# A set-up in another order: W1 is asked for only after the filter's Hankel copies

## What was changed

The rows move from W1's buffer to those of the router's weights, U and V (`wgc`, `ut`, `vg`), two pieces in each; these three now wait for their rows, with the stores counted by two semaphores. The GpSimd queue asks for the first x tile after four units of wmod, and for all eight W1 blocks in one go once both Hankel copies have landed. On TensorE the transposes of the first x tile come behind unit 13 (before: behind unit 3), units 14 to 19 run ahead of the tables, and unit 20 stands between the two convolutions. VectorE takes the first tile's layernorm behind the filter; ScalarE's rows and copies follow the new order. The gate gb and its broadcast move into the first tile.

```diff
@@ -149,8 +149,8 @@
     xsf = xs.ap().rearrange("p a b -> p (a b)")
     w2f = w2r.ap().bitcast(F32).rearrange("p a b c -> p (a b c)")
     wm_st = [w2f[:, 0:2048], w2f[:, 2048:4096], xsf[:, 2048:4096], xsf[:, 4096:6144]]
-    w1f = w1t.ap().bitcast(F32).rearrange("p a b c -> p a (b c)")
-    modr = [w1f[0:4, p // 2 % 2, E * (p % 2):E * (p % 2 + 1)] for p in range(6)]
+    rowf = [b.ap().bitcast(F32).rearrange("p a b -> p (a b)") for b in (wgc, ut, vg)]
+    modr = [rowf[p // 2][0:4, E * (p % 2):E * (p % 2 + 1)] for p in range(6)]
     gambc = tmp[:]
     rbr = hls[0:1, 0, :]
     junk = qsb.ap().bitcast(BF16)
...
@@ -205,10 +205,10 @@
         sp.dma_start(out=cin[:], in_=ch[:]).then_inc(S["c_d"], 16)
         for i in range(24):
             wmod_load(sp, i)
-        row_store(sp, 0, 2, "gate_ga")
-        row_store(sp, 2, 3, "row_cb")
-        row_store(sp, 1, 4, "row_sb")
-        row_store(sp, 3, 5, "gate_gb")
+        row_store(sp, 0, 2, "gate_ga", "rows_d")
+        row_store(sp, 2, 3, "row_cb", "rows_d")
+        row_store(sp, 1, 4, "row_sb", "rows_e")
+        row_store(sp, 3, 5, "gate_gb", "rows_e")
         for t in range(NT):
             if t:
                 z_transpose(sp, t)
@@ -222,7 +222,8 @@
                 if w == 1 and 0 < t and t + 1 < NT:
                     h2_transpose(sp, t + 1)
                 if w == 1 and t == TPB - 2:
-                    sp.wait_ge(S["rows_d"], 64)
+                    sp.wait_ge(S["rows_d"], 32)
+                    sp.wait_ge(S["rows_e"], 32)
                     bc_load(sp, 1, 0, "bcga_d")
                     bc_load(sp, 1, 1, "bcsb_d")
                     bc_load(sp, 1, 2, "bccb_d")
@@ -242,9 +243,9 @@
             sp.wait_ge(S["wm_used"], i - 3)
         sp.dma_start(out=wm_st[i % 4], in_=wmodh[i]).then_inc(S[f"wm_d{i % 4}"], 16)
 
-    def row_store(sp, kind, piece, ready):
+    def row_store(sp, kind, piece, ready, done):
         sp.wait_ge(S[ready], 1)
-        sp.dma_start(out=AP(bcs_h, kind * 4 * E, [[E, 4], [1, E]]), in_=modr[piece]).then_inc(S["rows_d"], 16)
+        sp.dma_start(out=AP(bcs_h, kind * 4 * E, [[E, 4], [1, E]]), in_=modr[piece]).then_inc(S[done], 16)
 
     def bc_load(eng, b, kind, done):
         slot_of = (0, 3, 2, 1)[kind]
@@ -287,30 +288,30 @@
 
 
     def gpsimd_program(pool):
+        pool.dma_start(out=welf, in_=welh.rearrange("p c j -> p (c j)")).then_inc(S["wel_d"], 16)
+        pool.dma_start(out=wlef, in_=wleh[:]).then_inc(S["wle_d"], 16)
+        pool.wait_ge(S["wm_used"], 4)
         x_load(pool, 0)
         pool.dma_start(out=ht_sb[:], in_=hth[:]).then_inc(S["ht_d"], 16)
-        pool.dma_start(out=welf, in_=welh.rearrange("p c j -> p (c j)")).then_inc(S["wel_d"], 16)
-        pool.dma_start(out=wlef, in_=wleh[:]).then_inc(S["wle_d"], 16)
         pool.dma_start(out=lnbc[:], in_=lnbh[:]).then_inc(S["lnb_d"], 16)
-        for q in range(4):
-            pool.wait_ge(S["wm_used"], 4 * q + 4)
+        pool.wait_ge(S["ccst_d"], 16)
+        pool.wait_ge(S["nnst_d"], 16)
+        for q in range(8):
             w1_load(pool, q)
-        pool.wait_ge(S["wm_used"], 20)
-        w1_load(pool, 4)
-        w1_load(pool, 5)
         pool.wait_ge(S["wm_used"], 24)
         x_load(pool, 1)
         for l in range(4):
             w2_cast_load(pool, l)
+        pool.wait_ge(S["sacol_mm"], 1)
+        pool.wait_ge(S["dvec_c"], 1)
         pool.dma_start(out=wgc.ap().rearrange("p c j -> p (c j)"), in_=rwh[:]).then_inc(S["rw_d"], 16)
+        pool.wait_ge(S["rows_d"], 32)
+        pool.wait_ge(S["bc_mm"], 2)
         pool.dma_start(out=ut.ap().rearrange("p c j -> p (c j)"), in_=uh[:]).then_inc(S["ut_d"], 16)
+        pool.wait_ge(S["rows_e"], 32)
+        pool.wait_ge(S["bc_mm"], 4)
         pool.dma_start(out=vg.ap().rearrange("p k d -> p (k d)"), in_=vh[:]).then_inc(S["v_d"], 16)
-        pool.wait_ge(S["gate_gb"], 1)
         pool.dma_start(out=gambc, in_=AP(gamh, 0, [[0, 128], [1, E]])).then_inc(S["gam_d"], 16)
-        pool.wait_ge(S["rows_d"], 64)
-        pool.wait_ge(S["bc_mm"], 4)
-        w1_load(pool, 6)
-        w1_load(pool, 7)
         x_load(pool, 2)
         for l in range(4, 16):
             w2_cast_load(pool, l)
@@ -384,7 +385,12 @@
             pe_dyn(pe, t)
 
     def pe_first(pe):
-        for p in range(8):
+        for p in range(4):
+            pe_w1(pe, 0, p)
+        pe.wait_ge(S["gate_gb"], 1)
+        pe.wait_ge(S["bcsb_c"], 2)
+        pe_bcast(pe, 5, 4)
+        for p in range(4, 8):
             pe_w1(pe, 0, p)
         pe_w2(pe, 0, 0)
         pe_h1(pe, 1)
@@ -435,19 +441,19 @@
 
     def pe_setup(pe):
         pe.wait_ge(S["silu"], 1)
-        pe_wmod(pe, 0)
+        for i in range(8):
+            pe_unit(pe, i)
         pe.wait_ge(S["cst_d"], 112)
-        pe_h1(pe, 0)
-        pe_wmod(pe, 1)
-        pe.wait_ge(S["h1_c"], 2)
         pe.wait_ge(S["row_sa"], 1)
         pe.wait_ge(S["row_ca"], 1)
         for k in range(16):
             mm = pe.transpose(psap[:, 0, 4 * k:4 * (k + 1)], modr[k // 8][:, 128 * (k % 8):128 * (k % 8 + 1)], i4[:, 0:4])
         mm.then_inc(S["sacol_mm"], 1)
-        pe_wmod(pe, 2)
+        for i in range(8, 11):
+            pe_unit(pe, i)
         pe.wait_ge(S["dvec_c"], 1)
         pe.matmul(psap[0:32, 1, 0:4], onef[0:1, 0:32], d0[0:1, 36:40], start=True, stop=True).then_inc(S["dbc_mm"], 1)
+        pe_unit(pe, 11)
         pe.wait_ge(S["frfi_c"], 1)
         pe.matmul(psap[0:32, 2, 0:64], dft[:, 0:32], tabs[:, 0:64], start=True, stop=False)
         pe.matmul(psap[0:32, 2, 0:64], dft[:, 32:64], tabs[:, 64:128], start=False, stop=True).then_inc(S["a_mm"], 1)
@@ -456,32 +462,33 @@
         pe.matmul(psap[0:32, 3, 0:32], tabs[:, 64:96], dft[:, 96:128], start=False, stop=True)
         pe.matmul(psap[0:32, 3, 32:64], tabs[:, 128:160], dft[:, 64:96], start=True, stop=False)
         pe.matmul(psap[0:32, 3, 32:64], tabs[:, 160:192], dft[:, 96:128], start=False, stop=True).then_inc(S["w_mm"], 1)
-        pe_wmod(pe, 3)
+        pe_unit(pe, 12)
+        pe_unit(pe, 13)
+        pe.wait_ge(S["sacol_c"], 1)
+        pe_h1(pe, 0)
+        for i in range(14, 20):
+            pe_unit(pe, i)
         pe_tables(pe)
         pe.wait_ge(S["gate_ga"], 1)
         pe_bcast(pe, 2, 2)
-        pe_unit(pe, 16)
         pe_lat(pe, 0)
-        pe_unit(pe, 17)
-        pe_syn(pe, 0)
-        pe_ws(pe, 0)
-        pe_unit(pe, 18)
-        pe_conv(pe, 0, 0)
-        pe_unit(pe, 19)
-        pe_conv(pe, 0, 1)
         pe.wait_ge(S["row_cb"], 1)
         pe.wait_ge(S["bcga_c"], 2)
         pe_bcast(pe, 3, 2)
+        pe_syn(pe, 0)
         pe.wait_ge(S["row_sb"], 1)
         pe_bcast(pe, 4, 4)
-        pe_wmod(pe, 5)
+        pe_ws(pe, 0)
+        pe_conv(pe, 0, 0)
+        pe_unit(pe, 20)
+        pe_conv(pe, 0, 1)
+        for i in range(21, 24):
+            pe_unit(pe, i)
         pe_h2(pe, 0)
-        pe.wait_ge(S["gate_gb"], 1)
-        pe_bcast(pe, 5, 4)
 
     def pe_tables(pe):
         pe.wait_ge(S["wels_c"], 1)
-        pe.wait_ge(S["sacol_c"], 1)
+        pe.wait_ge(S["h1_c"], 2)
         pe.wait_ge(S["ccst_d"], 16)
         pe.wait_ge(S["nnst_d"], 16)
         for c in range(4):
@@ -509,18 +516,10 @@
         pe.matmul(psap[:, bank, :], i4[:, 4:132], modr[piece][:, 0:512], start=True, stop=True)
         pe.matmul(psap[:, bank + 1, :], i4[:, 4:132], modr[piece][:, 512:1024], start=True, stop=True).then_inc(S["bc_mm"], 1)
 
-    def pe_wmod(pe, piece):
-        if piece in (2, 4):
-            pe.wait_ge(S["row_sa" if piece == 2 else "row_ga"], 1)
-        if piece in (3, 5):
-            pe.wait_ge(S["row_ca" if piece == 3 else "row_cb"], 1)
-        for u in range(4):
-            pe_unit(pe, 4 * piece + u)
-
     def pe_unit(pe, i):
         piece, u = i // 4, i % 4
-        if i == 16:
-            pe.wait_ge(S["row_ga"], 1)
+        if u == 0 and piece >= 2:
+            pe.wait_ge(S[("row_sa", "row_ca", "row_ga", "row_cb")[piece - 2]], 1)
         pe.wait_ge(S[f"wm_d{i % 4}"], 16 * (i // 4 + 1))
         for j in range(2):
             for h in range(2):
@@ -821,6 +820,8 @@
             v.scalar_tensor_tensor(h2k[:, g, :], tmp[:], rst[:, 1, g:g + 1], bcg[:, 3, :],
                                    ALU.mult, ALU.add).then_inc(S["h2_c"], 1)
             v.drain()
+        if n == 0:
+            v_gate(v, 5, "row_gb", "gate_gb")
         v_moments(v, 2, lambda g: h2k[:, g, :])
 
     def v_clip(v, n, g):
@@ -878,7 +879,6 @@
         v.memset(oneb[:], 1.0)
         v.memset(onef[:], 1.0)
         v.drain().then_inc(S["cst_c"], 1)
-        v_norm1(v, 0)
         v_x00(v)
         v_wel(v)
         v_wle(v)
@@ -886,6 +886,7 @@
         v.wait_ge(S["sacol_mm"], 1)
         v.tensor_copy(sacol.ap().rearrange("p a b -> p (a b)"), psap[:, 0, 0:64]).then_inc(S["sacol_c"], 1)
         v_filter(v)
+        v_norm1(v, 0)
         v_uv(v, 0)
         v_gate(v, 2, "row_ga", "gate_ga")
         v_tables(v)
@@ -895,7 +896,6 @@
         v_x2(v, 0, 0)
         v_x2(v, 0, 1)
         v_h2(v, 0)
```

(20 more changed lines are left out.)

## What the kernel has to compute

```python
mod = (silu(c) @ wmod).reshape(16, 6, 1, 1024)          # sa, ca, ga, sb, cb, gb
ga, gb = gate(ga), gate(gb)                             # sign times max(|.|, 0.25)
h = layernorm(x) * (1 + ca) + sa
# D: one number from h[0, 0, :]; filt = wave_filter(D, 1024), the same for all tokens
x1 = ifft(fft(h) * filt).real
bits = x1 @ W_el + b_el > 0;  corrected = golay(bits)
x = x + ga * (x1 + corrected @ W_le + b_le)
h = layernorm(x) * (1 + cb) + sb                        # x: (16, 2048, 1024)
static = gelu(h @ W1.T) @ W2.T                          # 1024 -> 4096 -> 1024
dyn = top-8 routing of h over 512 neurons with U, V, gamma
return x + gb * (static + dyn)
```

## The kernel as it stood

| | |
|---|---|
| time before, median of 3 runs | 1402.09 us (1400.32 to 1403.78) |
| the profiled execution's own time | 1399.81 us |
| its span, slowest core | 1398.8 us (cores: 1370.2 to 1398.8) |
| TensorE (PE) busy | 1306.3 us, 93% |
| VectorE (DVE) busy | 762.5 us, 55% |
| ScalarE (ACT) busy | 311.0 us, 22% |
| DMA moved | 236.39 MB, mean 169 GB/s |
| PE busy, first 8 of 40 slices, in tenths | 6 7 5 9 8 8 6 7 |
| DMA busy, first 8 of 40 slices, in tenths | 8 9 9 5 8 9 9 6 |

### One profiled run, no edit

One profiled execution on the slowest core, in us unless ns is written; L12 is line 12 of the kernel. 1 busy time (PEld: TensorE's weight loads), 2 busy tenths in 40 slices (PEclk: granted clock), 3 DMA queues, 4 the chain that ended last, 5 costly groups with the idle time before them and its releaser, 6 DMA issues.

```text
span 1398.8 us, 21660 instructions; the slowest of 8 cores (1370.2 to 1398.8 us)
## 1 busy us (share of the span) xinstructions
PE 1306.3 (93%) x7773; PEld 747.1 (53%) x7773; DVE 762.5 (55%) x1747; ACT 311.0 (22%) x463; POOL 51.7 (4%) x100
## 2 busy tenths in 40 slices
PE   6759886789999999999979999999999999999997
PEld 1112443356565656565646665665656565656574
DVE  3323524776666665666555757565655665665421
ACT  1101241221212122222203121212121222213220
POOL 1000200000000000000000000000000000000000
PEclk9978898989999999999989999999999999999999
DMA  8995899635646463756466465656465757573544
GB/s 280 264 230 153 160 197 220 160 124 130 193 114 210 121 203 129 211 129 211 128 150 175 146 187 130 203 127 187 126 204 125 209 128 211 129 208 102 166 135 144
DMA packets 131067, 236.39 MB, mean 169 GB/s; under 512 B 82467, under 2 KB 82775, under 8 KB 126482
## 3 DMA queue, kind: packets, MB, share of 16 engines
q1 hardware_dynamic: 116528, 180.20, 45.0%
q0 software_dynamic: 13536, 54.21, 16.6%
q10 hardware_dynamic: 898, 0.59, 0.2%
HBM read 211.05 MB, written 25.24 MB: 169 GB/s over the span
## 4 chain that ended last, share of the span: by engine, by line
PE 79%; DMA 12%; DVE 4%; DVEq 1%; issue 1%; SPq 1%; ACT 1%; POOL 0%; ACTq 0%; POOLq 0%
PE ps L634 29%; PE ps L654 29%; DMA w2r<-W2T 4%; PE ps L527 4%; PE ps L669 3%; PE ps L615 3%; PE ps L612 3%; DMA xs<-wmod 3%; PE ps L587 2%; PE ps L584 2%; DMA w2r<-w2bf_scr 2%; DMA w2bf_scr<-w2r 1%; DMA h2k<-ext_scr 1%; PE ps L559 1%; DMA ext_scr<-zt 1%
## 5 line engine op out<-in xcount | busy, mean ns | idle before, releaser
L654 PE MATMUL ps<-w2r,hid 128*128 128x512 bf16 x2048 | 460.4, 383 | 28.7 <-DMA w2r<-W2T 18.0
L634 PE MATMUL ps<-h2t,w1t 128*128 128x256 bf16 x4096 | 465.1, 274 | 0.2 <-ACT hid L1212 0.2
L634 PEld LDWEIGHTS ps<-h2t,w1t 128*128 128x128 bf16 x4096 | 398.1, 98 | 63.2 <-issue 8.5
L654 PEld LDWEIGHTS ps<-w2r,hid 128*128 128x128 bf16 x2048 | 200.1, 99 | 273.8 <-issue 45.5
L1212 ACT ACTIVATE hid<-ps 128x512 bf16<-128x512 f32 x256 | 152.7, 597 | 406.0 <-PE ps L634 405.5
L794 DVE TENSOR_TENSOR tmp<-ps,qsb 128x512 f32<-128x512 f32 x32 | 22.1, 692 | 167.0 <-ACT qsb L1188 166.9
L768 DVE TENSOR_SCALAR h1t<-h1t,sacol 128x256 bf16<-128x256 bf16 x128 | 34.3, 343 | 127.3 <-DMA h1t<-xnb 127.3
L741 DVE BATCH_NORM_STATS2 st<-xs 128x6 f32<-128x512 f32 x128 | 79.1, 681 | 22.8 <-DMA xs<-x 18.4
L868 DVE TENSOR_TENSOR tmp<-ps,bcg 128x512 f32<-128x512 f32 x64 | 41.2, 686 | 55.7 <-PE ps L669 53.0
L1194 ACT ACTIVATE hls<-ps 128x512 f32<-128x512 f32 x32 | 19.1, 597 | 222.4 <-PE ps L615 222.4
L612 PE MATMUL ps<-wgc,h2t 128*128 128x512 bf16 x256 | 62.0, 386 | 1.5 <-ACT h2t L1094 1.5
(11 more groups left out here) (197 smaller groups left out, 884.8 us busy)
## 6 DMA issues: line engine op xcount, KB each, us to landing
w2r<-w2bf_scr SPq DMA_DIRECT2D x240, 512.0 KB, 4.5
xs<-x POOLq DMA_DIRECT2D x32, 512.0 KB, 7.2
out<-xs POOLq DMA_DIRECT2D x32, 512.0 KB, 3.0
w2r<-wmod SPq DMA_DIRECT2D x12, 1024.0 KB, 12.0
xs<-wmod SPq DMA_DIRECT2D x12, 1024.0 KB, 15.4
w1t<-W1T POOLq DMA_DIRECT2D x8, 1024.0 KB, 16.1
w2r<-W2T POOLq DMA_DIRECT2D x16, 512.0 KB, 12.8
w2bf_scr<-w2r SPq DMA_DIRECT2D x16, 512.0 KB, 8.8
```

What stands on the lines that cost most here:

```text
L634: mm = pe.matmul(psap[:, 2 + p % 2, T * j:T * (j + 1)], w1t[:, grp, c, o:o + 128], h2t[:, t % 2, c, :], start=(c == 0), stop=(c == 7))
L654: mm = pe.matmul(bout[g][h], hid[:, w % 2, 2 * i + j, 128 * g:128 * (g + 1)], w2r[:, k % 4, j, 512 * h:512 * (h + 1)], start=(w == 0 and i ...
```

## On the chip

The kernel now needs 1.3% less time.

| | before | after |
|---|---|---|
| time, median | 1402.24 us (1400.32 to 1403.78) | 1383.92 us (1382.22 to 1386.14) |
| ratio, 95% interval | | 0.9871 (0.985 to 0.9892) |
| span of the profiled execution, slowest core | 1398.8 us | 1381.2 us |
| spans of the eight cores | 1370.2 to 1398.8 us | 1368.3 to 1381.2 us |

The change makes the kernel 1.3% faster, 18.3 us. On another chip, with another set of runs, the ratio was 0.9852 (0.9817 to 0.9887). Some executions fall into a slower state, in which the cores of one die or both show a lower granted clock; every comparison here leaves them out, so that a few rest on two or three times.

What follows compares the result with a forecast made beforehand. Set-up and first token tile bound the kernel, with DMA the limit when asked: 27 us idle less 11 us new idle lands W2 blocks about 16 us earlier, most reaching the end: 1385 us, range 1370 to 1401.

Steps and rivals of the forecast that it cites:

- idle stretch: Set-up, around the filter's tables, 101 to 157 us: DMA engines left idle, about 19 + 8 = 27 us of unused transfer time.
- the 11 us of new idle time: Set-up, wmod running alone: 20 units, each 3.53 us on TensorE against 3.0 us of transfer, leave DMA idle 11 us.
- the price of a unit of wmod: Set-up loads: one unit's transfer takes about 3.0 us, from the hardware queue's 36.1% of 260 us for 31.54 MB.
- later tiles are untouched: After the set-up and first token tile, up to about 290 us: the change leaves the later tiles as they were.
- TensorE's wait for the Hankel copies: Set-up, ahead of the tables: 19.03 us, landed at 100.4; copies share DMA with early W1 blocks; named as idle time's cause.

## Review

### Why the prediction was right

**The main cause.** The kernel is faster because the DMA engines no longer stand idle in the set-up. Up to the router's first product in tile 0 (the eighth W2 block has then been used) they were idle for 27.9 us on average over the cores before, and for 9.2 us after. The same bytes move in that time (wmod, W1, the first eight blocks of W2 and the small weights). Busy and idle time add up to that start by definition; what the runs add is that the busy part stays at 196 to 202 us in eight traces of five set-ups, and that the gain goes when idle time is put back: with W1's blocks 6 and 7 loaded late again, the engines were idle for 25.7 us and the ratio was 0.9965. With the change the product came 17.3 us earlier on average (224.4 to 207.1 us), and the time fell by 18.3 us, to 0.9871.

**The idle stretch was the right term.** The prediction took the unused DMA time around the filter's tables, 27 us on core 2 (the slowest before), subtracted 11 us that would newly be left idle while wmod runs at TensorE's pace, and took the difference, 16 us, as the gain. The 27 us were right: from 100 to 160 us core 2 had 26.5 us idle, and after the change core 7 (the slowest then) has 0.2 us there; the DMA share from 101 to 130 us went from 0.35 to 1.01. The tables also started where it said, at 87.7 us on average (forecast 88).

**Two sizes were off, and they cancelled.** That 1385 us was forecast and 1383.9 us measured is in part luck. The first size is the 11 us of new idle time. Ahead of 100 us the engines were idle for 5.6 us on average before and for 8.2 us after: 2.6 us more. So the eighth W2 block landed at 204.2 us on the slowest core, 24 us earlier, and not near 212 us. A part of this is arithmetic: the price of a unit of wmod, 3.0 us, was that of a megabyte, and a unit is 1.05 MB, 3.1 us, which turns the 11 us into 8. Why it was less still was not tested; the first x tile and the small weights moved in that stretch too. The second size is "later tiles are untouched", which was wrong. From the start of tile 1 to the end the slowest core took 1398.8 - 297.3 = 1101.5 us before and 1381.2 - 273.8 = 1107.4 us after, and all cores 4.2 us more on average. So of some 24 us won on the slowest core, 6 us were given back. In the seventh tile three broadcast loads stand in the queue ahead of W2 blocks; TensorE waits there for W2 7.1 us on average before and 11.3 us after. With these loads left out (the second sequence then worked with the first one's rows) the wait is 1.4 us in both kernels, and the cores take the same 1089.7 and 1089.9 us from tile 1 to the end. So the 4 us on average were given back behind those loads.

**The cause of the idle stretch was told too narrowly.** The prediction put it on TensorE's wait for the Hankel copies (the filter read back), which share the DMA with W1. The copies do land sooner (7.4 instead of 15.1 us). But when W1 alone was made to wait for the copies, in the old order, the tables began 15 us sooner than before, at 80.4 us, and the router came within 1 us of where the profile of before has it (9 us earlier than on the same chip): the last units of wmod then had to be loaded beside W1, and W2, which takes over their buffers, wasn't asked for until 149 us on the slowest core, while two W1 blocks still waited for their place. And with the new order and W1 asked for early the tables began at 108.4 us, later than before, and the kernel was still 1.06% faster (0.9894). An early start of the tables was worth little by itself; what counted is that there was always something to transfer that was allowed to start.

**What the parts are worth.** On one chip, in one trace each, tile 1 began on average at 299.2 us with the set-up of before, at 289.8 us with W1's wait for the copies alone, at 283.2 us with the new order and all of W1 early, and at 276.8 us with both. The new order gives about 16 us and the wait about 6 us on top. Most of the order's part is the rows' new place, which lets W1's blocks 6 and 7 come early: when these were put behind U, V and gamma again, about where they had been, tile 1 began at 292.6 us and the ratio was 0.9965 instead of 0.9894. That was on another chip, where the whole change brought 276.5 us. The wait's share rests on the traces; the intervals of the times (0.9868 to 0.9919 without it, 0.985 to 0.9892 and 0.9817 to 0.9887 with it) overlap.

**What stays open.** Why the wait behind the broadcast loads grew is not settled. The loads take longer: 5.9 to 10.4 us by core before, 7.5 to 11.5 us after. After the change the cores reach them closer together (tile 1 within 6 us, before within 25 us), so they may slow each other down. The other traces do not bear this out by itself: with W1's wait alone and with blocks 6 and 7 late the cores began tile 1 within the same 12 us, and the wait was 8.8 us in one and 11.7 us in the other. No run set the cores apart, so the cause stays open.

### What to carry to other kernels

Where a stage moves a fixed set of bytes and the DMA share is near 1 at its end, add up the idle DMA time ahead of that point and ask which transfer could have filled it and what forbids it (here a buffer lent to small rows, and weights waiting for staging buffers). In this kernel an earlier result on a compute engine (the tables at 80.4 us) helped only as far as it let such a transfer start earlier. When the metric is the slowest core, look at the spread of all cores before sizing a gain: here the mean start of tile 1 moved by 17.3 us, the latest by 25 us.

### What the runs showed of the hardware

A small copy of 224 KB landed in 15.1 us on core 2 before, beside wmod and W1 (5.5 to 15.6 us over the cores), in 7.4 us on core 7 after the change (5.2 to 8.2 us), and in 3.3 us on core 2 with the wait alone in the old order (3.3 to 4.4 us), where the DMA share from 50 to 80 us was 0.83. With the new order and W1 early again it took 12.0 to 16.9 us, so it is W1 beside the copies that slowed them here, and not the order. And GB/s says little of how busy the engines are: with mostly wmod to move, core 5 after the change had 307 GB/s at a share of 0.94 in the first 50 us; with W1 being cast, core 7 had 207 GB/s at 1.01 from 101 to 130 us. A megabyte written cost on average 3.0 us of all engines on the hardware queue and 5.7 us on the casting one (core 7 after, first 260 us).
